# Second attention with mask, scale and peak in one VectorE instruction; fewer weight splits on GpSimd; another order and layout of the loads at the start

### What does this kernel compute?

```python
x = x + L0_xattn(layernorm(x), ctx, ctx, mask, ...)   # 32 heads in 8 groups, causal, bias b_o
x = x + L0_ffn(layernorm(x), w1, w2, w3)              # ternary weights, gated
x = x + L1_xattn(layernorm(x), ctx, ...)              # below
x = x + L1_ffn(layernorm(x), ...)                     # below

def L1_xattn(x, h_ctx_kv, wq, wk, wv, wo, wk_ctx, wv_ctx, q_norm_w, k_norm_w):
    q = rms_norm((x @ wq).reshape(B, L, 16, 128), q_norm_w)
    k = rms_norm((x @ wk).reshape(B, L, 4, 128), k_norm_w)
    v = (x @ wv).reshape(B, L, 4, 128)
    k_ctx = rms_norm((h_ctx_kv @ wk_ctx).reshape(B, T, 4, 128), k_norm_w)
    v_ctx = (h_ctx_kv @ wv_ctx).reshape(B, T, 4, 128)
    q = q * cos + rotate_half(q) * sin
    k = k * cos + rotate_half(k) * sin
    k_full, v_full = concat([k_ctx, k]), concat([v_ctx, v])      # 256 + 256 keys, each repeated for 4 heads
    scores = einsum('blhd,bmhd->bhlm', q, k_full) / sqrt(128) + mask   # causal on the last 256 keys
    return einsum('bhlm,bmhd->blhd', softmax(scores), v_full).reshape(B, L, 2048) @ wo

def L1_ffn(x, ...):                                   # 8 experts, the best 2 of each token
    for e in range(8):
        g = x @ base_gate + x @ gate_A[e] @ gate_B[e] * 0.25
        u = x @ base_up + x @ up_A[e] @ up_B[e] * 0.25
        h = silu(g) * u
        oe = h @ base_down + h @ down_A[e] @ down_B[e] * 0.25
        out = out + share_of_e * oe
    return out
```

### What was edited?

- Second attention: the mask matmul is gone. One VectorE instruction reads the scores from the bank, multiplies by the query's scale, adds the mask, writes the result to E, and leaves the minimum as the exponential's shift; queries are negated beforehand through their rope tables, the mask through its sign. ScalarE forms the exponentials in place in E. A score bank is used again when that VectorE instruction is done.
- WD and WDB are no longer split: their products, with HS and ys, are single fp32 matmuls. The WG splits move ahead, in two parts.
- Start: CT, wq, wk, wv, WKC and WVC are loaded with the two rows of a partition adjacent in memory (and the columns of xn are transposed accordingly), bo is loaded later on another queue, WG before WO, and VectorE's fill of Qt is moved behind the norm.

```diff
@@ -125,13 +125,10 @@
-SPLIT_ORDER = "WKC WVC WK WQ WA WV WG".split()
+WG_FIRST = 3
+SPLITS = [(n, PIECES.get(n, 1)) for n in "WKC WVC WK WQ WA".split()] + [("WG", WG_FIRST), ("WV", PIECES["WV"]), ("WG", PIECES["WG"] - WG_FIRST)]
...
-LATE_PIECES = ([("WB", w, t, n) for w in range(2) for t in range(ET1) for n in range(2)] + [("WD", m, min(m + 2, MT1)) for m in range(0, MT1, 2)]
-               + [("WDA", m, m + 1) for m in range(MT1)] + [("WDB", t, t + 2) for t in range(0, ET1, 2)])
-
-
-IN_ATTENTION = len(LATE_PIECES) - 2
+LATE_PIECES = [("WB", w, t, n) for w in range(2) for t in range(ET1) for n in range(2)] + [("WDA", m, m + 1) for m in range(MT1)]
@@ -160,7 +157,7 @@
-    p.mask1 = p.sb("mask1", [P, S], BF16)
+    p.mask1 = p.sb("mask1", [P, T1 + S], BF16)
@@ -173,7 +170,7 @@
-    order = [n for n in SPLIT_ORDER for _ in range(PIECES.get(n, 1))] + [n for n, *_ in LATE_PIECES]
+    order = [n for n, pieces in SPLITS for _ in range(pieces)] + [n for n, *_ in LATE_PIECES]
@@ -185,7 +182,7 @@
         dst = words_f32(p.weight[n])
-        src = p.a[n].rearrange("(k p) n -> p k n", p=P)
+        src = p.a[n].rearrange("(p k) n -> p k n" if n in ("WKC", "WVC") else "(k p) n -> p k n", p=P)
@@ -290,10 +287,10 @@
                 sp.dma_start(p.X[:, 0, :], x[:, 0, :]).then_inc(s_x, 16)
-                sp.dma_start(wk[:, :, :], a["wk0T"].rearrange("(k p) n -> p k n", p=P)).then_inc(s_wk, 16)
+                sp.dma_start(wk[:, :, :], a["wk0T"].rearrange("(p k) n -> p k n", p=P)).then_inc(s_wk, 16)
...
                 sp.dma_start(mask_i[:, :], a["mask_tok"]).then_inc(s_m, 16)
-                sp.dma_start(wv[:, :, :], a["wv0T"].rearrange("(k p) n -> p k n", p=P)).then_inc(s_wv, 16)
+                sp.dma_start(wv[:, :, :], a["wv0T"].rearrange("(p k) n -> p k n", p=P)).then_inc(s_wv, 16)
@@ -305,7 +302,9 @@
                     sp.dma_start(Qt[rows, G0:2 * G0, :], parked[x].rearrange("(g r) n -> r g n", g=G0)).then_inc(p.loaded["queries"], 16)
-                load_weights(p, sp, "WVC WK WQ")
+                load_weights(p, sp, "WVC")
+                sp.dma_start(bo[:, :], a["bo0"].broadcast_to([P, D])).then_inc(s_bo, 16)
+                load_weights(p, sp, "WK WQ")
@@ -314,7 +313,7 @@
                 sp.dma_start(p.wealth[:, :], a["wealth"]).then_inc(p.loaded["conf"], 16)
-                load_weights(p, sp, "WV WA WO WG")
+                load_weights(p, sp, "WV WA WG WO")
@@ -349,34 +348,36 @@
-                g.dma_start(p.mask1[:, :], a["mask1"]).then_inc(p.loaded["mask"], 16)
+                g.memset(p.mask1[:, 0:T1], 0.0)
+                g.dma_start(p.mask1[:, T1:T1 + S], a["mask1"]).then_inc(p.loaded["mask"], 16)
                 g.wait_ge(s_qp, 6)
                 g.wait_ge(s_ct, 16)
                 g.tensor_copy(p.CTS[:, 0, :, :], CT[:, :, :]).then_inc(s_cts, 1)
                 g.wait_ge(s_cts, 1)
                 g.tensor_tensor(p.CTS[:, 1, :, :], CT[:, :, :], p.CTS[:, 0, :, :], ALU.subtract).then_inc(s_cts, 1)
+                rank_picks(p, g, s_picks)
+                split_weights(p, g, "WKC WVC WK")
                 g.wait_ge(s_bo, 16)
                 g.wait_ge(s_xn, 1)
                 g.tensor_tensor(p.X[:, :, :], p.X[:, :, :], bo[:, :].rearrange("p (o d) -> p o d", o=1).broadcast_to([P, TB, D]), ALU.add).then_inc(s_xb, 1)
-                rank_picks(p, g, s_picks)
-                split_weights(p, g, "WKC WVC WK")
                 g.wait_ge(s_inv, 1)
                 for i, w in enumerate(parts):
                     g.tensor_scalar(w, w, p.inv[:, i // KD:i // KD + 1], MAGIC, ALU.mult, ALU.add).then_inc(s_pass, 1)
                 for i in range(0, HT0, 2):
                     w = p.w3[:, i:i + 2, :]
                     g.tensor_scalar(w, w, p.inv[:, 2:3], MAGIC, ALU.mult, ALU.add).then_inc(s_pass, 1)
+                g.wait_ge(p.loaded["mask"], 16)
+                g.tensor_scalar(p.mask1[:, T1:T1 + S], p.mask1[:, T1:T1 + S], -1.0, None, ALU.mult).then_inc(s_xb, 1)
                 split_weights(p, g, "WQ")
 
             @block.scalar
             def _(act):
                 act.dma_start(p.X[:, 1, :], a["x"].rearrange("(t p) d -> p t d", p=P)[:, 1, :]).then_inc(s_x1, 16)
-                act.dma_start(CT[:, :, :], a["ctxT"].rearrange("(k p) n -> p k n", p=P)).then_inc(s_ct, 16)
-                act.dma_start(wq[:, :, :], a["wq0T"].rearrange("(k p) n -> p k n", p=P)).then_inc(s_wq, 16)
+                act.dma_start(CT[:, :, :], a["ctxT"].rearrange("(p k) n -> p k n", p=P)).then_inc(s_ct, 16)
+                act.dma_start(wq[:, :, :], a["wq0T"].rearrange("(p k) n -> p k n", p=P)).then_inc(s_wq, 16)
                 act.dma_start(cols[:, :], a["cols"]).then_inc(s_cols, 16)
                 act.wait_ge(s_eng, 3)
                 bring_table(act, ACT.Ln)
-                act.dma_start(bo[:, :], a["bo0"].broadcast_to([P, D])).then_inc(s_bo, 16)
@@ -465,10 +466,6 @@
-                v.wait_ge(s_warm, 1)
-                v.wait_ge(s_fixb, 2)
-                v.tensor_scalar(Qt[ROW_M:ROWS, G0:2 * G0, :].rearrange("p (a b) n -> p a (b n)", b=2), p.warm[ROW_M:ROWS, :].rearrange("p (o n) -> p o n", o=1).broadcast_to([ROWS - ROW_M, G0 // 2, 512]),
-                                fix[ROW_M:ROWS, 0:1], None, ALU.add).then_inc(s_fix, 1)
@@ -486,6 +483,10 @@
+                v.wait_ge(s_warm, 1)
+                v.wait_ge(s_fixb, 2)
+                v.tensor_scalar(Qt[ROW_M:ROWS, G0:2 * G0, :].rearrange("p (a b) n -> p a (b n)", b=2), p.warm[ROW_M:ROWS, :].rearrange("p (o n) -> p o n", o=1).broadcast_to([ROWS - ROW_M, G0 // 2, 512]),
+                                fix[ROW_M:ROWS, 0:1], None, ALU.add).then_inc(s_fix, 1)
@@ -582,7 +583,7 @@
-                        mm = pe.transpose(bank[2][:, k * S + t * P:k * S + (t + 1) * P], p.xn[:, t, k * P:(k + 1) * P], p.identf[:, :])
+                        mm = pe.transpose(bank[2][:, k * S + t * P:k * S + (t + 1) * P], p.xn[:, t, k:D:KD], p.identf[:, :])
@@ -812,6 +813,7 @@
+                split_weights(p, g, "WG", slice(0, WG_FIRST))
@@ -1052,7 +1054,7 @@
-        nm, bias, sm, rs = (sb(n, [P, 2, REP1]) for n in ("nm", "bias", "sm", "rs"))
+        bias, sm, rs = (sb(n, [P, 2, REP1]) for n in ("bias", "sm", "rs"))
@@ -1089,6 +1091,7 @@
+                split_weights(p, g, "WG", slice(WG_FIRST, None))
@@ -1109,8 +1112,7 @@
-                split_weights(p, g, "WG")
-                split_late(p, g, slice(0, IN_ATTENTION))
+                split_late(p, g, slice(0, None))
@@ -1146,8 +1148,8 @@
                     act.wait_ge(s_nb, REP1 * u + h + 1)
-                    act.activation(E[:, u % 2, h, :], Sb(h)[:, :], ACT.Exp, bias=bias[:, u % 2, h:h + 1],
-                                   scale=rq[:, 1, REP1 * u + h:REP1 * u + h + 1], accum_out=sm[:, u % 2, h:h + 1]).then_inc(s_e, 1)
+                    act.activation(E[:, u % 2, h, :], E[:, u % 2, h, :], ACT.Exp, bias=bias[:, u % 2, h:h + 1], scale=-1.0,
+                                   accum_out=sm[:, u % 2, h:h + 1]).then_inc(s_e, 1)
@@ -1201,8 +1203,8 @@
                 v.wait_ge(p.loaded["qkw"], 16)
-                for table, w in ((CK, 1), (SK, 1), (CQ, 0), (SQ, 0), (SQ2, 2)):
-                    v.tensor_scalar(table, table, p.qkw[:, w:w + 1], None, ALU.mult).then_inc(s_tab, 1)
+                for table, w, sign in ((CK, 1, 1.0), (SK, 1, 1.0), (CQ, 0, -1.0), (SQ, 0, -1.0), (SQ2, 2, -1.0)):
+                    v.tensor_scalar(table, table, p.qkw[:, w:w + 1], sign, ALU.mult, ALU.mult).then_inc(s_tab, 1)
@@ -1240,12 +1242,8 @@
                     v.wait_ge(s_s, REP1 * u + h + 1)
-                    ch.add(v.tensor_reduce(nm[:, u % 2, h:h + 1], Sb(h)[:, :], AX.X, ALU.max, negate=True))
-
-                def shift(u, *heads):
-                    ch.wait()
-                    for h in heads:
-                        v.tensor_scalar(bias[:, u % 2, h:h + 1], nm[:, u % 2, h:h + 1], rq[:, 1, REP1 * u + h:REP1 * u + h + 1], None, ALU.mult).then_inc(s_nb, 1)
+                    v.tensor_tensor_reduce(E[:, u % 2, h, :], Sb(h)[:, :], p.mask1[:, :], rq[:, 1, REP1 * u + h:REP1 * u + h + 1], 3e38,
+                                           ALU.add, ALU.min, bias[:, u % 2, h:h + 1]).then_inc(s_nb, 1)
@@ -1268,7 +1266,6 @@
-                    shift(0, 2 * i, 2 * i + 1)
@@ -1276,13 +1273,11 @@
-                shift(1, 0, 1)
...
-                        shift(u + 1, 2, 3)
@@ -1292,7 +1287,6 @@
-                            shift(u + 2, h)
@@ -1351,11 +1345,10 @@
                 pe.wait_ge(p.ctx_sems["ktlo"], 2)
-                pe.wait_ge(p.loaded["mask"], 16)
...
                     if u >= 1:
-                        pe.wait_ge(s_e, REP1 * (u - 1) + h + 1)
+                        pe.wait_ge(s_nb, REP1 * (u - 1) + h + 1)
@@ -1363,8 +1356,8 @@
                     for i, (x, y) in enumerate(TERMS):
-                        pe.matmul(Sb(h)[:, :], half(QT[:, REP1 * u + h, :, :], x), half(p.KT[:, u, :, :], y), start=(i == 0), stop=False)
```

(46 more changed lines are left out.)

### What does the profiler show before the change?

How to read it: one execution, slowest core, us unless ns; L and a number is a source line. 1 busy time by engine, 2 the same in 40 slices (tenths; PEclk the granted TensorE clock), 3 DMA queues, 4 the chain that set the end, 5 groups by cost and what they waited for, 6 DMA issues and landing times. The chain is left out here.

```text
span 188.8 us, 3675 instructions; the slowest of 8 cores (184.9 to 188.8 us)
## 1 busy us (share of the span) xinstructions
PE 174.0 (92%) x1389; PEld 125.5 (66%) x1389; DVE 129.1 (68%) x298; ACT 96.8 (51%) x197; POOL 94.1 (50%) x127
## 2 busy tenths in 40 slices
PE   7579999999998998999999999989979999999993
PEld 2267666566567644699846555749838898888862
DVE  6725777888968997499796979462058716666762
ACT  2208899445646535536589487573433742232220
POOL 8903951999500824401799999999950000000000
PEclk9969999999999999999999999999999999999999
DMA  5649938999998000799990000000000000000000
GB/s 148 70 90 250 313 81 234 268 280 311 313 276 326 28 0 0 208 298 285 304 352 33 0 0 0 3 0 0 0 2 3 0 3 0 3 0 2 3 0 28
DMA packets 13061, 21.32 MB, mean 113 GB/s; under 512 B 1907, under 2 KB 8948, under 8 KB 12788
## 3 DMA queue, kind: packets, MB, share of 16 engines
q1 hardware_dynamic: 11814, 20.20, 35.8%
q10 hardware_dynamic: 942, 0.79, 2.4%
q0 software_dynamic: 288, 0.10, 0.5%
HBM read 20.85 MB, written 0.33 MB: 112 GB/s over the span
## 5 line engine op out<-in xcount | busy, mean ns | idle before, releaser
L1727 PE MATMUL d<-zm,WB 128*128 128x256 bf16 x168 | 19.3, 272 | 0.3 <-DVE zm L1603 0.3
L510 DVE TENSOR_REDUCE NM<-pair 128x2 bf16<-128x512 f32 (+1 forms) x24 | 16.0, 687 | 4.4 <-PE pair L650 2.1
L1727 PEld LDWEIGHTS d<-zm,WB 128*128 128x128 bf16 x168 | 16.3, 98 | 2.3 <-issue 0.5
L940 POOL TENSOR_TENSOR WB<-WB 128x448 bf16<-128x448 f32 x16 | 15.0, 979 | 0.0
L1149 ACT ACTIVATE E<-c,bias,rq 128x512 f32<-128x512 f32 x16 | 12.3, 772 | 5.2 <-DVE bias L1248 5.2
L1383 PE MATMUL c<-ropeT,kv_room 128*128 128x512 f32 (+2 forms) x40 | 14.1, 468 | 0.9 <-DVE ropeT L1263 0.9
L452 ACT ACTIVATE PT<-pair 128x512 f32<-128x512 f32 x24 | 12.7, 611 | 3.3 <-PE pair L674 3.3
L88 PE MATMUL pair<-warm 128*128 128x512 bf16 x37 | 10.6, 426 | 3.4 <-DMA wq<-wq0T_in 2.1
L1366 PE MATMUL c<-kv_room,QT 128*128 128x512 bf16 x48 | 13.0, 387 | 0.1
L1243 DVE TENSOR_REDUCE nm<-c 128x1 f32<-128x512 f32 x16 | 10.9, 686 | 2.5 <-PE c L1367 2.1
L82 ACT ACT_TABLE_LOAD x8 | 10.3, 1283 | 3.1 <-issue 3.0
(11 more groups left out here) (292 smaller groups left out, 452.8 us busy)
## 6 DMA issues: line engine op xcount, KB each, us to landing
WB<-WB_in SPq DMA_DIRECT2D x1, 3584.0 KB, 17.0
WQ<-WQ_in SPq DMA_DIRECT2D x1, 2048.0 KB, 14.1
WO<-WO_in SPq DMA_DIRECT2D x1, 2048.0 KB, 20.4
WG<-WG_in SPq DMA_DIRECT2D x1, 1792.0 KB, 22.9
WDA<-WDA_in SPq DMA_DIRECT2D x1, 1792.0 KB, 24.5
raw<-w12T_in SPq DMA_DIRECT2D x1, 1408.0 KB, 9.4
WA<-WA_in SPq DMA_DIRECT2D x1, 1024.0 KB, 13.1
WD<-WD_in SPq DMA_DIRECT2D x1, 896.0 KB, 20.1
```

The source lines that it names most:

```text
L510: v.tensor_reduce(out, src, AX.X, ALU.max, negate=True).then_inc(s_fa, 1)
L940: return g.tensor_tensor(half(words, 1), words_f32(words), half(words, 0), ALU.subtract)
L1727: mm = pe.matmul(lora(m, w), half(p.WB[:, w, t, m * P:(m + 1) * P, :], x), zm[:, y, w, t, :], start=(i == 0), stop=(i == 3 * ET1 - 1))
```

### What were the times without the change?

| what | us, or as said |
|---|---|
| median of 3 runs | 190.0 (188.76 to 190.26) |
| profiled execution, its own time | 190.65 |
| span of its slowest core (core 5) | 188.8 |
| spans of the eight cores | 184.9 to 188.8 |
| TensorE's granted clock on core 5, 10 to 14 us | 0.64 of full speed; 1.00 before |
| mean granted clock of the cores at 184.9 us, and at 188.7 to 188.8 us | 0.998 and 1.000; 0.990 to 0.991 |
| TensorE, 98 to 112 us of core 5 | 14.00 busy (VectorE 11.03, GpSimd 13.76) |
| TensorE matmuls busy, slowest core | 174.0 (92%) |
| VectorE busy | 129.1 (68%) |
| ScalarE busy | 96.8 (51%) |
| GpSimd busy | 94.1 (50%) |

### What happened to the run time?

Change in run time: +2.2%.

The changed kernel took 193.94 us (median of 4 runs, 193.08 to 194.85) against 190.13 us for the kernel before (188.76 to 191.13): ratio 1.022, 95% interval 1.012 to 1.033. It became slower, and by its interval by more than 1%.

The account below looks back on a forecast made before the run. The prediction took TensorE to bound both later stages and a wait for a load to bound the start. It summed 190.0 - 2.2 (start) - 2.2 (second attention) - 0.3 (second feed-forward) = 185.3 us, range 182.8 to 188.4.

Parts of the forecast that it names:

- 2.2 us for the start: Start of the kernel: gain counted from fewer rows to fetch and bo out of the queue, as other waits take some.
- the wait for wq: Start: TensorE waits 2.11 us for wq; wq was expected about when xT is ready, a gain of 1.4 us.
- the clock behind it: Start, after the wq wait: granted clock 0.64 from 10 to 14 us; about 1 us more gained if it stays up.
- less in front of wq: Start: bo out of the queue and half as many rows for CT, wk, wq and wv, so wq comes earlier.
- GpSimd ends earlier: Second attention: GpSimd ends earlier, which helps VectorE's writes; counted within the 2.2 us there, with no size of its own.
- Second attention, "2.2 us": Second attention: gain from sixteen mask matmuls gone (1.8 us), one combined VectorE instruction, banks free before the exponentials, GpSimd ending earlier.
- the estimate of 0.75 to 1.1 us: Second attention: time of VectorE's combined instruction, replacing reduction (686 ns) and scale multiplication (211 ns), leaving its load about the same.
- the way to slower that the prediction named: Second attention: combined instruction takes 1.6 us or more beside busy GpSimd, adding about 7 us, ending near 193 us; slower 0.06.
- about 0.3 us gained: Second feed-forward: net of 0.8 us added by the WD products and 1 us less at the end.
- 0.8 was counted: Second feed-forward: seven WD products as fp32, 0.46 us each against 0.34 us for three bf16 ones, add 0.8 us.
- The 1 us at the end: End of second feed-forward: YS step of 0.43 us and hand-overs go, half of WDB's products run before the last ys.
- the 4.7 forecast: Whole kernel: forecast gain from 190.0 to 185.3 us, made of 2.2 (start), 2.2 (second attention) and 0.3 (second feed-forward).

### Why was the prediction wrong?

The prediction was 185.3 us with 0.81 for faster, against 190.0 us for the kernel before; measured were 193.94 us and a ratio of 1.022.

**Main cause.** Two moves of the change give GpSimd's weight splits a place where VectorE has to wait for them. With both taken back, and all else of the change kept, the kernel took 188.21 us, ratio 0.993 (0.990 to 0.996), instead of 1.022.

- The WG splits moved ahead of the second attention's scores. There they run beside VectorE's SBUF work of the first feed-forward and of the second attention's start: the quantisation of h took 1.12 us instead of 0.59, and the stretch from hqT (the first feed-forward's input) to the keys of the second attention 29.10 us instead of 26.37 on the mean of the cores. With these splits alone put back it took 26.38 us, and the ratio fell from 1.022 to 1.003.
- bo's load moved between those of WVC and WK, and its add between the WK splits and the passes over the ternary weights. Both hold GpSimd back: with the start's changes alone, the wait for WK's load cost 2.4 us and the add 1.1 us, as against the same kernel with bo as before. In the changed kernel the WQ splits ended at 50.79 us instead of 48.23 on the mean of the cores. VectorE's first rounding of the ternary weights ended 0.75 us after the last of them (in eight of eight cores before, six of eight after): one instruction of 8.14 us on the slowest core, where it takes 0.89 us with the splits moved away. (The multiplication of the mask by -1, 0.86 us on GpSimd, stands ahead of the WQ splits too; it stayed in all runs of the changed kernel, and what it costs was not measured.) TensorE stood idle for 3.67 us behind it, and on that core its granted clock was 0.82 from 44 to 56 us, part of it at 1.2 GHz instead of 2.4. The clock fell there on three of the eight cores, those with the longest roundings. The changes of the start alone made the kernel 1.3% slower; with bo as before they gave 0.9964 (0.992 to 1.001).

The Trainium skill, SBUF — State Buffer, section "Who interferes with whom", says that VectorE in a two-port mode and GpSimd exclude each other, the second to come being blocked for the whole instruction of the first. The traces agree on the blocking. In length they show the rounding passed over through a run of up to eight splits of 1.0 us each, and not through one. On two cores of the changed kernel VectorE came first and took 1.79 and 1.24 us; GpSimd's splits then ended at 54.59 and 53.98 us instead of 48.13 to 51.44, and the stage ended no earlier, since it ends when all engines are done.

**The step that failed: "2.2 us for the start".** The prediction counted 1.4 us for the wait for wq and about 1 us for the clock behind it. The wait did go, and the clock stayed up from 10 to 14 us (before, it had fallen there on two of the eight cores). But the prediction took a gain at 11 us for a gain at the end. VectorE reached the rounding 2.44 us earlier, and the first add to X came 0.04 us later. The prediction read the new place of bo's load only as less in front of wq, and did not ask what it stands in front of now. With bo as before, the start's other changes gave 0.4% (0.9964, 0.992 to 1.001), some 0.7 us of the 2.2, and not clear of noise. The sign that was there to read: before, the rounding already took 2.92 us and 0.88 us for the same shape, and GpSimd was busy with splits through the long one. Nor is the gain at the start as steady as one profile suggests: the projection began at 8.57 us on the mean of the cores in the changed kernel, and at 9.07 to 9.83 us in the five other profiled kernels with the same start, against 10.28 and 9.83 us in the two without it.

**The step that was missing: the WG splits.** The prediction said that GpSimd ends earlier and that this helps. It does end earlier, and the way from XO to the logits fell from 4.10 to 3.54 us. It did not price where the 7.4 us of WG splits went: 2.7 us lost.

**Second attention, "2.2 us".** The mechanism was right, and 1.8 us came on the mean of the cores: 1.25 us from the first score matmul to the copy of XO, and 0.56 us behind it. With the WG splits and bo put back, the first of these was 1.95 us (44.3 to 42.4) on the five cores whose clock stayed full, 2.5 in all; on the other three the clock fell near 92 us and they took 44.9 to 45.1 us. The combined instruction took 744 ns, and 81 ns more to read out its minimum, 0.82 us against the estimate of 0.75 to 1.1 us and the 0.90 us of the two instructions before. So the way to slower that the prediction named, this instruction at 1.6 us, did not occur; the loss came another way. Alone, this part gained nothing that can be measured (190.91 us, ratio 1.003): on five cores GpSimd's splits then ended the stage, on the other three the clock fell near 92 us. With the splits of WD and WDB gone as well, the way from XO to the logits was 3.54 us on all cores.

**Second feed-forward, "about 0.3 us gained".** 0.35 us were lost. The WD products cost 0.43 instead of 0.34 us each, 0.6 us for seven where 0.8 was counted. The 1 us at the end did not come: in the program nine filling matmuls of 1.94 us stand ahead of the WDB products, so an earlier ys starts nothing. Before, TensorE was idle for only 0.33 us behind these nine, and no more than that could go; WDB itself rose from 1.54 to 1.74 us.

**What is left of the forecast.** With the WG splits and bo put back the gain was 1.3 us (ratio 0.993) of the 4.7 forecast. By the profiles the last add came 2.4 us earlier on the mean of the cores: 1.0 at the first add to X, 1.8 in the second attention and up to the logits, less 0.35 behind. The time goes by the slowest core, and in that profile the three slowest cores are the three whose clock fell near 92 us. Why it fell on these is not known.

### What carries over to other kernels?

Idle time of GpSimd is not free for work that reads and writes SBUF: look at what VectorE does in the same stretch, and hold a VectorE instruction that takes several times its own best duration against GpSimd's rows. A gain at the start is worth what the next meeting point leaves of it: here GpSimd came last there, and the same change had put a load and an add ahead of its work. When a load is moved, ask what it now stands in front of.

### What did the runs show of the hardware?

- One VectorE TENSOR_SCALAR of 128x1408, fp32 to bf16 in SBUF, took 0.88 us with GpSimd idle, and up to 8.59 us beside eight GpSimd splits in a row; it ended 0.75 us after the last of them.
- When VectorE got in before or between the splits, the same instruction took 1.24 and 1.79 us, and single GpSimd splits beside VectorE's work took up to 1.75 us instead of 1.03.
- TensorE's granted clock fell to 0.50 of full speed behind the roundings that took longest (7.76 to 8.14 us in the changed kernel), not behind those of 6.74 us and less there; with the start's changes alone it fell behind those of 6.47 us and more, not behind 4.65 us and less.
- VectorE's combined multiply, add and minimum over a 128x512 bank, written to SBUF, took 744 ns, 58 ns more than the plain reduction (686 ns), with GpSimd busy beside it. The minimum is then read out by a further instruction of 81 ns.
- ScalarE's exponential of 128x512 took 712 ns from SBUF and 772 ns from the bank with a scale for each row.
